# An outer-product contraction (2048 x 16384 by 16384 x 256): first group reordered, low parts one unit behind, head loads on two queues, sixteen warm-up matmuls

**Profiler page.** The page is one execution under the profiler, slowest core; times in us unless marked ns, Lnnn a source line. Parts: engine busy times, 40 slices in busy tenths (PEclk is TensorE's granted clock), DMA queues, the critical chain, the costliest instruction groups (busy, mean ns, idle before and its releaser), DMA issues.

```text
span 713.2 us, 7738 instructions
## 1 busy us (share of the span) xinstructions
PE 702.9 (99%) x3082; PEld 578.3 (81%) x3082; DVE 612.9 (86%) x319; ACT 282.3 (40%) x179; POOL 0.2 (0%) x4
## 2 busy tenths in 40 slices
PE   8899999999999999999999999999999999999997
PEld 5688888888888888888888888888888888888885
DVE  6899999988888898888888889888898988888851
ACT  4444443343344334433433443343334334433421
POOL 0000000000000000000000000000000000000000
PEclk9999999999999999999999999999999999999999
DMA  8920202002010110202002020020101201000003
GB/s 258 411 97 30 90 29 89 29 29 88 29 59 29 50 68 29 88 0 88 29 29 88 0 88 29 29 88 29 59 29 32 86 29 64 24 29 0 1 1 118
DMA packets 11672, 44.16 MB, mean 62 GB/s; under 512 B 1424, under 2 KB 1680, under 8 KB 9744
## 3 DMA queue, kind: packets, MB, share of 16 engines
q1 hardware_dynamic: 11088, 43.00, 17.3%
q10 hardware_dynamic: 576, 1.05, 0.5%
HBM read 41.94 MB, written 2.10 MB: 62 GB/s over the span
## 4 chain that ended last, share of the span: by engine, by line
PE 96%; DMA 2%; SPq 1%; DVE 0%; issue 0%
PE acc L351 96%; DMA x_rot<-x_rows 2%; SPq L142 1%; SPq L140 0%; SPq L146 0%; DVE z L270 0%; DVE zl L279 0%; DVE x_rot L343 0%; SPq L134 0%
## 5 line engine op out<-in xcount | busy, mean ns | idle before, releaser
L192 ACT CAST zh<-z 128x2048 fp32r<-128x2048 f32 x120 | 229.9, 1916 | 382.3 <-PE acc L351 348.0
L261 DVE TENSOR_TENSOR zl<-z,zh 128x2048 fp32r<-128x2048 f32 x120 | 275.0, 2291 | 72.4 <-ACT zh L192 72.4
L351 PE MATMUL acc<-zh,wl 128*128 128x512 f32 x1024 | 279.3, 390 | 2.0 <-ACT zh L217 2.0
L351 PE MATMUL acc<-zh,wh 128*128 128x512 f32 x1024 | 279.3, 390 | 0.0
L253 DVE TENSOR_TENSOR z<-x_rot 128x2048 f32<-128x2048 f32 x120 | 274.4, 2287 | 0.0
L351 PE MATMUL acc<-zl,wh 128*128 128x512 f32 x1024 | 256.9, 390 | 2.1 <-DVE zl L279 2.1
L351 PEld LDWEIGHTS acc<-zl,wh 128*128 128x128 f32 x1024 | 192.4, 188 | 43.4 <-DVE zl L279 3.5
L351 PEld LDWEIGHTS acc<-zh,wl 128*128 128x128 f32 x1024 | 192.3, 188 | 42.8 <-DVE wl L285 2.8
L351 PEld LDWEIGHTS acc<-zh,wh 128*128 128x128 f32 x1024 | 192.6, 188 | 40.0
L285 DVE TENSOR_TENSOR wl<-w_raw,wh 128x1024 fp32r<-128x1024 f32 (+2 forms) x34 | 39.4, 1158 | 0.2
L183 ACT CAST wh<-w_raw 128x1024 fp32r<-128x1024 f32 (+2 forms) x34 | 33.9, 998 | 5.6 <-DMA w_raw<-w_pieces 5.6
(11 more groups left out here) (2 smaller groups left out, 0.2 us busy)
## 6 DMA issues: line engine op xcount, KB each, us to landing
w_raw<-w_pieces SPq DMA_DIRECT2D x31, 512.0 KB, 3.3
x_rot<-x_rows SPq DMA_DIRECT2D x15, 1024.0 KB, 4.8
x_rot<-x_rows SPq DMA_DIRECT2D x13, 512.0 KB, 13.5
x_rot<-x_rows SPq DMA_DIRECT2D x10, 256.0 KB, 6.2
out_t<-x_rot ACTq DMA_DIRECT2D x4, 256.0 KB, 3.4
out_t<-x_rot SPq DMA_DIRECT2D x4, 256.0 KB, 3.5
w_raw<-w_pieces SPq DMA_DIRECT2D x2, 128.0 KB, 4.7
w_raw<-w_pieces SPq DMA_DIRECT2D x1, 256.0 KB, 6.1
```

The source lines that it names most:

```text
L192: nc.scalar.copy(zh[:, j % RING, :], z[:, j % RING, :]).then_inc(zh_ready, 1)
L261: nc.vector.tensor_tensor(zl[:, j % RING, :], z[:, j % RING, :], zh[:, j % RING, :].bitcast(f32), ALU.subtract).then_inc(zl_ready, 1)
L351: return nc.tensor.matmul(acc[:, h, cols(n)], wj, zz[:, j % RING, cols(n)], start=start, stop=stop)
```

**Old kernel.**

| | before |
|---|---|
| time, median of 3 runs | 715.23 us (714.67 to 715.49) |
| span of the profiled execution | 713.2 us |
| PE busy | 702.9 us (99%) |
| DVE busy | 612.9 us (86%) |
| ACT busy | 282.3 us (40%) |
| chain that ended last | PE 96%, DMA 2%, SPq 1% |
| moved by DMA | 44.16 MB, 62 GB/s over the span |

**Reference program.**

```python
B, FIELD, H_PREV, H_NEXT = (2048, 128, 128, 256)   # batch as given by r_x0, r_x
outer = x0[:, :, None] * x[:, None, :]              # (2048, 128, 128), f32
out = jnp.einsum('bfp,ofp->bo', outer, W) + b       # W (256, 128, 128)
return out[:, :, None]                              # (2048, 256, 1)
```

**Modification.** The units of chunks 4 to 7 in the first 1024 columns now come ahead of those of chunks 0 to 3 in the last 1024; the second weight piece is therefore first used at unit 8 instead of 12, split after unit 5 instead of 9, and loaded behind unit 7 instead of unit 8. TensorE does wh*zh and wl*zh of a unit and then wh*zl of the unit before it. The first group's x0 and x come from copies in DRAM in which each quarter or half of the batch columns is contiguous, and the first weight piece from a copy in two parts of two chunks. ScalarE issues the load of the first unit's x and of the second of these parts. Sixteen warm-up matmuls on zeros stand at TensorE's start instead of ten.

```diff
--- before.py
+++ after.py
@@ -38,16 +38,19 @@
 
 
 HALF = BATCH // 2
+
 UNITS = ([(j, 0, NB) for j in range(PIECE)]
          + [(j, NB, HALF) for j in range(PIECE)]
+         + [(j, 0, HALF) for j in range(PIECE, CHUNKS)]
          + [(j, HALF, BATCH) for j in range(PIECE)]
-         + [(j, 0, HALF) for j in range(PIECE, CHUNKS)]
          + [(j, HALF, BATCH) for j in range(PIECE, CHUNKS)])
 
 FIRST_STEPS = [(0, 1), (1, 2), (2, PIECE)]
-SECOND_PIECE = 3 * PIECE
+FIRST_LOADS = [(0, 2), (2, PIECE)]
+SECOND_PIECE = 2 * PIECE
+FIRST_PIECE_DONE = 4 * PIECE
 SPLIT_SECOND = SECOND_PIECE - 3
-WARM_UP = 10
+WARM_UP = 16
 
 
 def steps_done(g, j):
@@ -66,10 +69,10 @@
 
 
 
-    return u - 2 * PIECE + 1 if u >= SECOND_PIECE else 0
-
-
-def build(nc, x0_rows, x_rows, w_pieces, bias_cols, out_t):
+    return u - PIECE + 1 if UNITS[u][0] >= PIECE else 0
+
+
+def build(nc, x0_rows, x0_quarters, x0_halves, x_quarters, x_halves, w_pieces, w_first, bias_cols, out_t):
     f32 = mybir.dt.float32
     f32r = mybir.dt.float32r
     ALU = mybir.AluOpType
@@ -92,7 +95,7 @@
     acc = nc.alloc_psum_tensor("acc", [P, HALVES, BATCH], f32)
 
 
-    first_w_loaded = [nc.alloc_semaphore(f"first_w{i}_loaded") for i in range(len(FIRST_STEPS))]
+    first_w_loaded = [nc.alloc_semaphore(f"first_w{i}_loaded") for i in range(len(FIRST_LOADS))]
 
     unit_loaded = [nc.alloc_semaphore(f"unit{u}_loaded") for u in range(len(UNITS))]
     unit_loads = [2 if j == 0 else 1 for j, _, _ in UNITS]
@@ -122,6 +125,17 @@
         act_banks = range(0, len(banks), 2)
         dve_banks = range(1, len(banks), 2)
 
+        def load_unit(queue, to, quarters, halves, u):
+
+            j, first, last = UNITS[u]
+            width = last - first
+            rows = quarters if width == NB else halves
+            queue.dma_start(to, rows[first // width, j:j + P, :]).then_inc(unit_loaded[u], DMA)
+
+        def load_first_w(queue, i):
+            j0, j1 = FIRST_LOADS[i]
+            queue.dma_start(w_raw[:, 0, j0:j1], w_first[i]).then_inc(first_w_loaded[i], DMA)
+
         @block.sync
         def _(sync):
             def load_x0(g, slot):
@@ -137,14 +151,12 @@
 
             for u, (j, first, last) in enumerate(UNITS):
                 if j == 0:
-                    sync.dma_start(x0_rot[:, 0, first:last], x0_rows[0:P, first:last]).then_inc(
-                        unit_loaded[u], DMA)
-                sync.dma_start(x_rot[:, j, first:last], x_rows[j:j + P, first:last]).then_inc(
-                    unit_loaded[u], DMA)
-                if u < len(FIRST_STEPS):
-                    j0, j1 = FIRST_STEPS[u]
-                    sync.dma_start(w_raw[:, 0, j0:j1], w_pieces[0, :, j0:j1]).then_inc(first_w_loaded[u], DMA)
-                if u == 2 * PIECE:
+                    load_unit(sync, x0_rot[:, 0, first:last], x0_quarters, x0_halves, u)
+                if u > 0:
+                    load_unit(sync, x_rot[:, j, first:last], x_quarters, x_halves, u)
+                if u == 0:
+                    load_first_w(sync, 0)
+                if u == 2 * PIECE - 1:
                     load_w(0, 1)
             load_x0(1, 1)
             sync.dma_start(bias[:], bias_cols[:, :]).then_inc(bias_loaded, DMA)
@@ -207,9 +219,11 @@
                         next_wh(g, j)
 
 
+            load_unit(act, x_rot[:, 0, 0:NB], x_quarters, x_halves, 0)
+            load_first_w(act, 1)
             for u, (j, first, last) in enumerate(UNITS):
                 if u < len(FIRST_STEPS):
-                    act.wait_ge(first_w_loaded[u], DMA)
+                    act.wait_ge(first_w_loaded[u // 2], DMA)
                     round_w(*FIRST_STEPS[u], 0)
                 act.wait_ge(z_ready, u + 1)
                 if slot_free(u):
@@ -221,7 +235,7 @@
                     round_w(0, PIECE, 1)
 
             act.wait_ge(w_loaded[0], DMA)
-            act.wait_ge(chunk_multiplied, SECOND_PIECE)
+            act.wait_ge(chunk_multiplied, FIRST_PIECE_DONE)
             round_w(0, PIECE, 0)
             with act.Fori(1, GROUPS - 1, 2) as g:
                 group(g)
@@ -385,13 +399,40 @@
                                  start=True, stop=True)
 
 
-            for u, (j, first, last) in enumerate(UNITS):
-
+            def unit_high(u, w_step):
+
+                j, first, last = UNITS[u]
+                blocks = range(first // NB, last // NB)
+                pe.wait_ge(zh_ready, u + 1)
+                if w_step:
+                    pe.wait_ge(wh_ready, w_step)
+                for h in range(HALVES):
+                    for n in blocks:
+                        product(wh, zh, j, h, n, start=(j == 0))
+                if w_step:
+                    pe.wait_ge(wl_ready, w_step)
+                for h in range(HALVES):
+                    for n in blocks:
+                        product(wl, zh, j, h, n)
+
+            def unit_low(u):
+                j, first, last = UNITS[u]
+                pe.wait_ge(zl_ready, u + 1)
+                for h in range(HALVES):
+                    for n in range(first // NB, last // NB):
+                        done = product(wh, zl, j, h, n)
+                done.then_inc(chunk_multiplied, 1)
+
+            for u in range(len(UNITS)):
                 if u < len(FIRST_STEPS):
-                    pe.wait_ge(wl_ready, u + 1)
-                if u == SECOND_PIECE:
-                    pe.wait_ge(wl_ready, splits_ready(0, PIECE))
-                passes(j, range(first // NB, last // NB), u + 1, start=(j == 0))
+                    unit_high(u, u + 1)
+                elif u == SECOND_PIECE:
+                    unit_high(u, splits_ready(0, PIECE))
+                else:
+                    unit_high(u, 0)
+                if u > 0:
+                    unit_low(u - 1)
+            unit_low(len(UNITS) - 1)
 
             with pe.Fori(1, GROUPS - 1, 2) as g:
                 for j in range(CHUNKS):
@@ -415,7 +456,10 @@
 
 
     x0_rows = np.ascontiguousarray(np.concatenate([r_x0.T, r_x0.T]))
-    x_rows = np.ascontiguousarray(np.concatenate([r_x.T, r_x.T]))
+    x_rows = np.concatenate([r_x.T, r_x.T])
+
+    def column_blocks(rows, n):
+        return np.ascontiguousarray(rows.reshape(len(rows), n, BATCH // n).transpose(1, 0, 2))
 
     k = np.arange(P)
     f = (k[None, :] + CHUNKS * np.arange(GROUPS)[:, None]) % FIELD
@@ -424,10 +468,15 @@
     w_diag = w_by_pair[f[:, None, :], p[None, :, :]]
     w_pieces = np.ascontiguousarray(
         w_diag.reshape(GROUPS * PIECES, PIECE, P, H_NEXT).transpose(0, 2, 1, 3))
+    w_first = np.ascontiguousarray(
+        w_diag.reshape(-1, 2, P, H_NEXT)[:PIECE // 2].transpose(0, 2, 1, 3))
     bias_cols = np.ascontiguousarray(np.asarray(L0_rec_b).reshape(HALVES, P).T)
 
     nc = bacc.Bacc("TRN2", target_bir_lowering=False, num_devices=1)
-    arrays = {"x0_rows": x0_rows, "x_rows": x_rows, "w_pieces": w_pieces, "bias_cols": bias_cols}
+    arrays = {"x0_rows": x0_rows,
+              "x0_quarters": column_blocks(x0_rows, BLOCKS), "x0_halves": column_blocks(x0_rows, 2),
+              "x_quarters": column_blocks(x_rows, BLOCKS), "x_halves": column_blocks(x_rows, 2),
+              "w_pieces": w_pieces, "w_first": w_first, "bias_cols": bias_cols}
     args = [nc.dram_tensor(name, a.shape, mybir.dt.from_np(a.dtype), kind="ExternalInput").ap()
             for name, a in arrays.items()]
     out = nc.dram_tensor("out_t", (HALVES, P, BATCH), mybir.dt.float32, kind="ExternalOutput").ap()
```

**Predicted.** TensorE never waits in steady state; only the first group counts, with VectorE nearly as tight. Clock 1.7, start 0.4 and wait 1.6 us, up to 3.7, less half the clock's gain, were put at 2.2 off: 713.0 us, range 711.0 to 715.8.

**Outcome.** The edit hardly moved the run time (-0.34%).

| | before | after |
|---|---|---|
| time, median | 714.78 us (714.67 to 715.49, 6 runs) | 712.46 us (712.38 to 712.69, 6 runs) |
| ratio | | 0.9966, 95% interval 0.9957 to 0.9976 |
| span of the profiled execution | 713.2 us | 710.5 us |

A forecast was written before the change was run, and what follows sets the result against it.

The forecast's parts named there:

- The amount, 2.2 us off to 713.0 us: Whole kernel: 2.2 us off expected, from gains of together up to 3.7 us; predicted 713.0 us, range 711.0 to 715.8.
- Only the first group counts: Steady state: TensorE never waits, about 90 matmuls per 20 us; only the first group can give or take time.
- The longer warm-up keeps the clock up: Kernel start: sixteen warm-up matmuls bridge TensorE's idle 2 us, avoiding the 0.50 clock from about 7.5 to 11 us; up to 1.7 us.
- The start 0.4 us earlier, by two queues and by taking wh first: Kernel start: loads on two queues and wh first bring the start some 0.4 us earlier.
- The wait of 1.6 us goes because the new order needs no second half of x0 there: First group: TensorE's 1.6 us wait for zl, behind a z waiting 1.91 us for x0 and x loads, goes.
- VectorE is nearly as tight as TensorE: First group: two VectorE operations of about 0.6 us a unit against 1.36 us of matmuls; absorbs about half the clock's gain.
- The rival, that the second weight piece lands near 17 us, units 6 to 8 slip by 3 us and the kernel takes 716.3 us: After unit 5: loads no faster, ScalarE and VectorE wait for the second weight piece; 716.3 us; slower given 0.10.
- near 14: After unit 5: contiguous copies and fewer issues were taken to bring the second weight piece in near 14 us.

**Why the prediction was right, and which of its steps were not.**

The main cause of the 2.3 us is the layout of the sources, a part of the change that the title doesn't name: the first group's x0 and x are read from DRAM in blocks that are contiguous instead of in rows 8 KB apart. With nothing but these copies the kernel before went from 714.80 to 711.88 us; with the rest of the change in and the old layout put back, it took 715.47 us. The DMA engines moved 336 GB/s instead of 233 in the first 15 us, the first z started at 4.31 instead of 5.47 us, and the z of unit 8 (the first unit of 1024 columns) at 16.97 instead of 19.05.

**The amount, 2.2 us off to 713.0 us: right, and in good part by luck.** Measured 2.3 us off, 712.46 us. The 2.2 us don't follow from the terms given, 1.7 for the clock, 0.4 for the start and 1.6 for a wait: they make 3.7, with half of the clock's gain taken off 2.85, and the other 0.65 us have no source. The 713.0 also counts from 715.23 us, the median of three executions; six give 714.78. And the account was partly wrong, with errors that cancelled, as follows.

**Only the first group counts: right.** From 40 us on the rows are the same, 90 matmuls in 20 us in both traces. TensorE reached its 47th real matmul 1.61 us earlier (19.32 against 20.93), and the later waits of before, of which the next was 0.51 us at 24 us, didn't come again.

**The longer warm-up keeps the clock up: the mechanism right, the size too big.** In the profiled executions the granted clock was 1.00 in all windows of the first 15 us, where it had been 0.50 for over 3 us. The forecast put it at 1.7 us, of which half would come through. With ten warm-up matmuls in the kernel after, the time rose by 0.36 us to 712.82 us. Six of its eight executions have a mean granted clock of 0.996, as the profiled one with the fall to 0.50 has, and a median of 712.90 us. Such a fall takes 0.0024 off the mean, so the two with 1.000 can't have had it; they took 712.33 and 712.37 us. So VectorE absorbs at least two thirds of the 1.7 us, not half. In the kernel before the term was smaller still: 15 of its 26 executions can't have had the fall (mean granted clock 0.999 or 1.000), and their median, 714.84 us, is that of the other 11, 714.86 us. The forecast read the term from the one profiled execution and took it for all. The Trainium skill, TensorE: Matmul & The Clock Gate, under Part 1: The HAM clock gate, says that the array starts throttled and that activity releases it; the trace agrees: the warm-up matmuls of after follow each other at 0.43 us until about 5.4 us, and the weight loads of the last five then take 0.96 us together.

**The start 0.4 us earlier, by two queues and by taking wh first: the size right, the cause not shown.** The first real matmul started at 6.49 instead of 6.96 us. But with both queues and wh first, and the old layout put back, it started at 7.20 us, and with the contiguous copies alone, on one queue, at 6.12 us. As the first weights land up to 1 us apart from trace to trace, one trace of each can't divide the 0.47 us; nothing shows that the queues gave it.

**The wait of 1.6 us goes because the new order needs no second half of x0 there: the step that failed.** The wait did go, but the fast copies had removed it. With the old order put back into the kernel after, the x0 load included, unit 8's z didn't wait at all (start at 15.91 us), and the kernel took 711.30 us, 1.2 us less than with the new order. The new order moves the split of the second weight piece ahead of unit 8, where VectorE has no slack: it spends 1.14 us on wl from 14.63 to 15.77 us, and unit 8 reaches TensorE 1.06 us later. The prediction named that split only as a wait for a late load; its own cost on VectorE, when the load is early, was not in the sum.

**VectorE is nearly as tight as TensorE: right, and more so than forecast.** From 5.94 us on, when it takes up the first weights, its rows show no wait up to 27 us. TensorE was to do wh*zl one unit late, so that it need not wait for zl; this lag bought nothing: without it the kernel took 712.06 us, 0.4 us less, and TensorE waited 0.5 us instead of 1.4. Its matmuls on zl are work that is ready, and the lag holds it back when the next zh is late. Whether the 0.4 us are the lag's is less sure, as the intervals of the two ratios overlap.

**The rival, that the second weight piece lands near 17 us, units 6 to 8 slip by 3 us and the kernel takes 716.3 us: not what happened, but sound.** In after the piece was there at 13.47 us, as forecast ("near 14"). With the old layout put back its cast started at 16.85 us, after a wait of 2.58 us, unit 6's matmuls started at 18.47 instead of 15.48 us, and the kernel took 715.47 us, no better than before with all the rest of the change in. So the whole outcome hung on the layout, which the prediction had named as an assumption, without a row for it.

The parts add up roughly: copies -3.0, warm-up -0.4, order +1.2, lag +0.4 us would leave -1.8; measured -2.3. The queues, the two-part first weight load and the pass order were not tried alone, and the terms depend on each other, so the 0.5 us between is not put down to any of them.

**What to carry to other kernels.**

When the start of a kernel is fed by loads, divide bytes by time in that stretch and set it beside the DMA share: a share of 0.97 at 207 GB/s, where another stretch moves 411, says that the transfers are slow and not that there are too many; look then at how the source rows lie before changing the order of the work. When two engines are nearly level, price each part of a change on the tighter one: here 1.7 us given to TensorE were worth 0.5 at most, and 1.1 us put on VectorE cost 1.2. What one profiled execution shows of the clock need not hold for the others: compare the mean granted clock of each before a fall is counted as a cost. Holding ready work back behind work that may be late pays only where the ready work isn't ready.

**What was not expected of the hardware.**

- **Source layout.** A row of an x quarter is 2 KB on both sides, and yet the rate depends on how the rows lie. Putting only the layout back in the kernel after, rows 8 KB apart, gave 277, 270, 297 and 287 GB/s in the windows from 2 to 15 us, where rows that follow each other gave 343, 371, 408 and 411. With only the layout changed in the kernel before, its 234, 207 and 210 GB/s (2 to 5, 5 to 8 and 12 to 15 us) became 248, 381 and 418. The Trainium skill, DMA: Bandwidth & Descriptors, under Latency and other measured facts, gives 207 GB/s for copies between HBM tensors at a row pitch of 512 KiB, 164 at 2 MiB and 103 at 4 MiB, and advises to pad the pitch or to lay tiles out contiguously; the loss here came at a pitch of 8 KB, and whether it is the same effect no run here shows. The copies are also arrays of their own, at other places in DRAM, which wasn't tried apart from the pitch. The rate of before isn't uniform: 382 GB/s from 8 to 12 us, 210 from 12 to 15, with loads of the same arrays. Why is open.
- **The clock's record.** The granted clock reads 1.00 during the warm-up, while its matmuls of 512 columns start 0.43 us apart, as real matmuls do in before where the record says 0.50. So at the start of these traces the record can't be trusted, and the spacing tells the level.
- **The first load's landing.** The same 128 KB weight load was first usable at 5.06 us in one trace and at 6.07 us in another, in kernels that differed only in the number of warm-up matmuls. These two executions took 710.83 and 711.65 us, so that the later landing may well be in the time; the medians, 711.88 and 711.68 us, don't show it.
